# Gate and up matmuls moved into the last two channel tiles, and earlier loads with more slots for the output projection

## The chip, the cores and the metric

The kernel runs on the 8 cores of one Trainium2 chip. Each core takes two of the sixteen sequences and works alone. The metric is the device time of the slowest core, in microseconds (us). Engines are named as in the profile: PE (TensorE), PEld (its weight loads), DVE (VectorE), ACT (ScalarE), POOL (GpSimd) and SP (SyncE, which here only issues DMAs).

## What is computed

```python
xn = layernorm(x)                        # x: 16 x 2048 x 1024
x1, x2 = split(xn @ in_proj_w.T + b)     # 2048 channels each
u = silu(causal_conv4(x1) + conv_b)
h_t = dA * h_{t-1} + dB * u_t            # 16 states for each channel
y_t = sum_n C_n h_t                      # a recurrence over 2048 steps
s = (y * silu(x2)) @ out_proj_w.T + out_b
g = silu((silu(xn @ wg.T) * (xn @ wu.T)) @ wd.T)   # hidden size 3072
out = x + s * g
```

## The kernel before

A core has 4096 tokens. The work runs in stages, and each engine has its own instruction list, written by hand. Within a list everything is in order; between engines there are semaphore waits. The token-normalised input lies transposed in SBUF (`xnt`) for all stages up to the second-last.

**Channel tiles.** The 2048 channels are 16 tiles i of 128. A tile is worked off in eight steps `st`. In each step PE does one block of the recurrence as a Toeplitz product (`toeplitz`, L477, read out by DVE in L768), one block of outputs (`outputs`, L535 and L542, read out by ACT in L651), in the first steps the convolution of the next tile (L491, L497; read out by ACT, `u_evac`), and two input-projection groups as fillers (`in_proj`, L460, 8 matmuls each). `fillers(i)` says which: the eight `x1` groups of tile i+2 at steps 0 to 3, then the eight `x2` groups of tile i at steps 4 to 7. The last two tiles, 14 and 15, have no tile i+2; they get only their `x2`, one group a step from step 0 on. ACT reads an `x2` group into `sx2` (L633) only when DVE has gated the tile before (`gating`, L789, in step 1, after the transposition `y_transpose`, L784, in step 0), since `sx2` is a single buffer. The gated tile goes to DRAM (`xg_dr`, SP, L348).

**Feed-forward.** Four blocks `nb` of 1024 tokens. In each, 24 hidden tiles `mh`: gate and up, two groups of 8 matmuls each (L589). ACT reads out a gate group (L703), DVE an up group, multiplying the two into `hid` (L888). Then 16 groups of 24 matmuls (`f2`, L599) by `wd`; ACT puts their silu into one of four slots of `gst` (L712) and SP stores the slot to `g_dr` (L386). Both PE banks `ps_g` alternate between successive groups. Weight slabs come through four slots, loaded by POOL (L416), which also loads `wd` (L423), after the last gated tile is stored, and at the end of the last gate and up stage `wout` (L429).

**Output projection (stage e).** 32 groups q of 128 tokens, two halves of 16 matmuls (L612), from `wout` and the gated input `xgc`, loaded in 8 pieces s of 512 tokens through two slots. DVE adds the bias (L900), multiplies by `g` (`gin`, three slots, L904) and adds `x` (`xo`, three slots, L907). SP, in one list, waits for q, stores it (L393), sometimes loads an `xgc` piece (L357), then loads `xo` (L364, after the store of its slot has landed) and `gin` (L370) for q+3.

Before the last block's stores SP issues both first `xgc` pieces and the first three `xo` and `gin`:

```python
            for nb in range(NB):
                if nb == NB - 1:
                    ...
                    load_xgc(0)
                    load_xgc(1)
                    for q in range(3):
                        load_xo(q)
                        load_gin(q)
                for tt in range(8):
                    for half in range(2):
                        ...
                        e.wait_ge(act_evac, taken["f2", nb, tt, half])
                        e.dma_start(out=g_dr[...], in_=gst[...]).then_inc(g_out[k % 4], 16)
```

Of the kernel before, what the change touches and what calls it, by code (L numbers as in the profile page):

```python
# [20 lines left out]
NK = D // 128  # L21
# [17 lines left out]
NE = 24  # L39
PACK = (("b1s", 32), ("convws", 64), ("cns", 8), ("ktab", NE))  # L40
# [5 lines left out]
def fillers(i):  # L46

    x2 = [("x2", i, p) for p in range(NP)]
    if i + 2 < NI:
        both = [("x1", i + 2, p) for p in range(NP)] + x2  # L50
        return {(st, k): both[2 * st + k] for st in range(8) for k in range(2)}
    return {(st, 0): x2[st] for st in range(8)}


def gemm_order():

    for p in range(NP):
        yield ("x1", 0, p)
        yield ("x1", 1, p)
    for i in range(NI):  # L60
        at = fillers(i)
        for st in range(8):
            for k in range(2):
                if (st, k) in at:
                    yield at[st, k]
    for nb in range(NB):
        for mh in range(NH):
            for p in range(2):
                yield ("gate", nb, mh, p)
            for p in range(2):  # L70
                yield ("up", nb, mh, p)
        for tt in range(8):
            for half in range(2):
                yield ("f2", nb, tt, half)
    for q in range(NQ):
        for half in range(2):
            yield ("e", q, half)
# [27 lines left out]
def slab_order():  # L105
# [3 lines left out]
    for i in range(NI):  # L109
        if i + 2 < NI:  # L110
            yield ("x1", i + 2)
        yield ("x2", i)
    for nb in range(NB):
        for mh in range(NH):
# [4 lines left out]
def build_nc():  # L119
# [23 lines left out]
    with ExitStack() as es:  # L143
# [62 lines left out]
        gin = wsl[:, 0:3072]  # L206
# [46 lines left out]
        xgc_in = [sem("xgc_in%d" % k) for k in range(2)]  # L253
        xo_in = [sem("xo_in%d" % k) for k in range(3)]
        gin_in = [sem("gin_in%d" % k) for k in range(3)]
        eg_done = sem("eg_done")
        ex_done = sem("ex_done")
        y_out = [sem("y_out%d" % k) for k in range(3)]
# [24 lines left out]
        wout = xnt[:, 0:16384]  # L283

        def xgc(s):
            return xnt[:, 16384 + 8192 * (s % 2):16384 + 8192 * (s % 2 + 1)]
# [23 lines left out]
        def sync_program(e):  # L310
# [43 lines left out]
            def load_xgc(s):  # L354
                if s >= 2:
                    e.wait_ge(gemm_done, no["e", 4 * (s - 2) + 3, 1] + 1)
                e.dma_start(out=xgc(s).rearrange("p (k t) -> p k t", k=NI),  # L357
                            in_=xg_dr[:, :, 512 * s:512 * (s + 1)].rearrange("k p t -> p k t")).then_inc(xgc_in[s % 2], 16)

            def load_xo(q):  # L360
                if q >= 3:
                    e.wait_ge(y_out[q % 3], 64 * (q // 3))
                for r in range(4):
                    e.dma_start(out=xo[32 * r:32 * r + 32, 1024 * (q % 3):1024 * (q % 3 + 1)],  # L364
                                in_=x_rows[4 * q + r]).then_inc(xo_in[q % 3], 16)

            def load_gin(q):
                if q >= 3:
                    e.wait_ge(eg_done, 2 * (q - 2))
                e.dma_start(out=gin[:, 1024 * (q % 3):1024 * (q % 3 + 1)], in_=g_dr[q]).then_inc(gin_in[q % 3], 16)  # L370

            for nb in range(NB):
                if nb == NB - 1:
                    for k in range(4):
                        e.wait_ge(g_out[k], 16 * 4 * nb)
                    e.wait_ge(gemm_done, no["up", nb, NH - 1, 1] + 1)
                    load_xgc(0)
                    load_xgc(1)
                    for q in range(3):
                        load_xo(q)  # L380
                        load_gin(q)
                for tt in range(8):
                    for half in range(2):
                        k = 2 * tt + half
                        e.wait_ge(act_evac, taken["f2", nb, tt, half])
                        e.dma_start(out=g_dr[8 * nb + tt, :, 512 * half:512 * (half + 1)],  # L386
                                    in_=gst[:, 512 * (k % 4):512 * (k % 4 + 1)]).then_inc(g_out[k % 4], 16)
            for k in range(4):
                e.wait_ge(g_out[k], 16 * 4 * NB)
            for q in range(NQ):  # L390
                e.wait_ge(ex_done, 2 * (q + 1))
                for r in range(4):
                    e.dma_start(out=out_rows[4 * q + r],  # L393
                                in_=xo[32 * r:32 * r + 32, 1024 * (q % 3):1024 * (q % 3 + 1)]).then_inc(y_out[q % 3], 16)
                if q % 4 == 3 and q // 4 + 2 < NP:
                    load_xgc(q // 4 + 2)
                if q + 3 < NQ:
                    load_xo(q + 3)
                    load_gin(q + 3)
            for k in range(3):  # L400
                e.wait_ge(y_out[k], 64 * len(range(k, NQ, 3)))

        def gpsimd_program(e):
# [14 lines left out]
            first = slab_no["gate", 0, 0]  # L418
# [3 lines left out]
            for k in range(NH):  # L422
                e.dma_start(out=wd[:, 1024 * k:1024 * (k + 1)], in_=wdt[k]).then_inc(wd_in, 16)  # L423
                load_slab(first + 4 + k)
            for w in range(first + 4 + NH, len(slabs)):
                load_slab(w)
            e.wait_ge(gemm_done, no["up", NB - 1, NH - 1, 1] + 1)
            for k in range(NI):
                e.dma_start(out=wout[:, 1024 * k:1024 * (k + 1)], in_=woutt[k]).then_inc(wo_in, 16)  # L429

        def tensor_program(e):
# [22 lines left out]
            def in_proj(key):  # L454
# [4 lines left out]
                for k in range(NK):  # L459
                    ins = e.matmul(ps[:, :], w[:, 128 * k:128 * (k + 1)],  # L460
                                   xnt[:, TOK * k + 512 * p:TOK * k + 512 * (p + 1)],
                                   start=(k == 0), stop=(k == NK - 1))
# [101 lines left out]
            for i in range(NI):  # L564
                at = fillers(i)
                more = i + 1 < NI
                for st in range(8):
                    if more or st < 7:
                        toeplitz(*next_toep(i, st))
                    for k in range(2):  # L570
# [6 lines left out]
                        if (st, k) in at:  # L577
                            in_proj(at[st, k])
                    outputs(i, st)

            for nb in range(NB):
                for mh in range(NH):
                    for what in ("gate", "up"):
                        w = slab_ready((what, nb, mh))
                        for p in range(2):
                            ps = bank_free((what, nb, mh, p))
                            for k in range(NK):
                                lo = TOK * k + 1024 * nb + 512 * p
                                ins = e.matmul(ps[:, :], w[:, 128 * k:128 * (k + 1)], xnt[:, lo:lo + 512],  # L589
                                               start=(k == 0), stop=(k == NK - 1))  # L590
                            ins.then_inc(gemm_done, 1)
# [13 lines left out]
            for q in range(NQ):  # L605
                s, r = divmod(q, 4)
                if r == 0:
                    e.wait_ge(xgc_in[s % 2], 16 * (s // 2 + 1))
                for half in range(2):
                    ps = bank_free(("e", q, half))  # L610
                    for k in range(NI):
                        ins = e.matmul(ps[:, :], xgc(s)[:, 512 * k + 128 * r:512 * k + 128 * (r + 1)],  # L612
                                       wout[:, 1024 * k + 512 * half:1024 * k + 512 * (half + 1)],
# [3 lines left out]
        def scalar_program(e):  # L617
# [4 lines left out]
            def in_proj(key):  # L622
# [7 lines left out]
                else:  # L630
                    if i >= 1:
                        e.wait_ge(gate_done, i)
                    e.activation(sx2[:, 512 * p:512 * (p + 1)], ps, AF.Silu,  # L633
                                 bias=packed["b1s"][:, NI + i:NI + i + 1]).then_inc(act_evac, 1)

# [46 lines left out]
            for i in range(NI):  # L682
                at = fillers(i)
                more = i + 1 < NI
                for st in range(8):
                    for k in range(2):
# [4 lines left out]
                        if (st, k) in at:  # L691
                            in_proj(at[st, k])
                    y_evac(i, st)
            for nb in range(NB):
                for mh in range(NH):
                    for p in range(2):
                        ps = take(("gate", nb, mh, p))
                        n = NH * nb + mh
                        if n >= 2:
                            pb, pm = divmod(n - 2, NH)  # L700
                            e.wait_ge(dve_evac, taken["up", pb, pm, p])
                        lo = 1024 * (n % 2) + 512 * p
                        e.activation(gat[:, lo:lo + 512], ps, AF.Silu, scale=cns[:, 2:3]).then_inc(act_evac, 1)  # L703
                if nb == 0:
                    e.wait_ge(xg_out, 16 * NI)
                for tt in range(8):
                    for half in range(2):
                        ps = take(("f2", nb, tt, half))
                        k = 2 * tt + half
                        if 16 * nb + k >= 4:  # L710
                            e.wait_ge(g_out[k % 4], 16 * (4 * nb + k // 4))
                        e.activation(gst[:, 512 * (k % 4):512 * (k % 4 + 1)], ps, AF.Silu,  # L712
                                     scale=cns[:, 2:3]).then_inc(act_evac, 1)

        def vector_program(e):
# [69 lines left out]

            def gating(i):
# [67 lines left out]
            for i in range(NI):  # L854
                more = i + 1 < NI
# [20 lines left out]
            y_transpose(NI - 1)  # L876
            gating(NI - 1)
            for nb in range(NB):
                for mh in range(NH):
                    n = NH * nb + mh  # L880
                    for p in range(2):
                        key = ("up", nb, mh, p)
                        e.wait_ge(gemm_done, no[key] + 1)
                        e.wait_ge(act_evac, taken["gate", nb, mh, p])
                        if n == 8 and p == 0:
                            e.wait_ge(xg_out, 16 * NI)
                        lo = 1024 * (n % 2) + 512 * p
                        e.scalar_tensor_tensor(hid[:, 1024 * mh + 512 * p:1024 * mh + 512 * (p + 1)],  # L888
                                               ps_g[no[key] % 2][:, :], cns[:, 2:3], gat[:, lo:lo + 512],
                                               ALU.mult, ALU.mult).then_inc(dve_evac, 1)  # L890
            e.wait_ge(bob_in, 16)
            for q in range(NQ):
                for half in range(2):
                    n = 2 * q + half
                    t = eac[:, 512 * half:512 * (half + 1)]
                    cols = slice(1024 * (q % 3) + 512 * half, 1024 * (q % 3) + 512 * (half + 1))
# [3 lines left out]
                    e.tensor_tensor(t, ps_g[no["e", q, half] % 2][:, :], bob[:, 512 * half:512 * (half + 1)],  # L900
                                    ALU.add).then_inc(dve_evac, 1)
# [77 lines left out]
```

## Time and profile before

| what | value |
|---|---|
| time, median of 3 | 2196.99 us (2194.03 to 2198.82) |
| profiled execution | 2192.98 us |
| its span, slowest core (3) | 2191.1 us; the eight cores 2179.3 to 2191.1 |
| PE, DVE, ACT, POOL busy | 93%, 42%, 26%, 6% of the span |
| mean granted TensorE clock, core 3 | 0.969 |

The span runs from the first to the last instruction of a core; 1.9 us of the profiled execution lie outside it. The granted clock is the share of TensorE's full 2.4 GHz that it was given; it stands at 1.00 (2.4 GHz) or 0.50 (1.2 GHz), and values between are means over a stretch. PE's busy time counts matmuls in the pipeline; it doesn't say that they ran at the full clock.

### The profile page before, as it was taken

How to read it: one execution, taken by the hardware profiler on the slowest of the kernel's cores; microseconds unless marked ns; L12 is line 12 of the kernel's file. 1: busy time of each engine (PE TensorE's matmuls, PEld its weight loads, DVE VectorE, ACT ScalarE, POOL GpSimd, SP SyncE). 2: the span in 40 equal slices, each digit the busy share in tenths (PEclk: the TensorE clock that was granted, in tenths of full speed). 3: DMA queues.
4: the chain of work that ended last, by engine and by line, in shares of the span. 5: the costliest groups of instructions: out<-in, count | busy, mean ns of one | idle time of the engine just before them, and what ended most of it. 6: DMA issues, size and time to landing. Idle time of an engine off the chain costs nothing.

```text
span 2191.1 us, 41020 instructions; the slowest of 8 cores (2179.3 to 2191.1 us)
## 1 busy us (share of the span) xinstructions
PE 2032.5 (93%) x16512; PEld 994.4 (45%) x16512; DVE 922.7 (42%) x816; ACT 575.9 (26%) x855; POOL 139.7 (6%) x268
## 2 busy tenths in 40 slices
PE   2579999999999997899999999999999997799898
PEld 1345555555555553344444444444444443344333
DVE  6757777777777777322101220022101220045455
ACT  3444444444444443212112221112112220100000
POOL 0000000000000000121001110011001111000000
PEclk8789999999999998999999999999999999899988
DMA  9611111111111111595304551255304558247776
GB/s 217 160 38 35 34 39 38 35 39 54 34 39 38 34 39 45 105 151 82 54 27 70 77 77 32 42 77 77 61 27 63 77 77 160 68 129 205 221 210 198
DMA packets 92297, 180.05 MB, mean 82 GB/s; under 512 B 12626, under 2 KB 39506, under 8 KB 89938
## 3 DMA queue, kind: packets, MB, share of 16 engines
q0 software_dynamic: 38016, 69.22, 21.9%
q1 hardware_dynamic: 54100, 108.22, 17.0%
q8 instruction: 138, 2.26, 0.4%
q14 instruction: 43, 0.35, 0.0%
HBM read 201.51 MB, written 45.09 MB: 113 GB/s over the span
## 4 chain that ended last, share of the span: by engine, by line
PE 80%; DMA 7%; SPq 5%; DVE 3%; issue 3%; ACT 2%; DVEq 0%; ACTq 0%; POOL 0%; POOLq 0%
PE ps_g L589 30%; PE ps_g L460 20%; PE ps_g L599 14%; PE ps_y L497 5%; DMA out<-xo 3%; SPq L364 3%; PE ps_g L612 3%; DMA wsl<-g_dr 2%; PE ps_y L542 2%; PE ps_t L477 2%; PE ps_y L535 2%; PE ps_y L491 2%; SPq L393 1%; ACT xnt L673 1%; DMA xin<-x 1%
## 5 line engine op out<-in xcount | busy, mean ns | idle before, releaser
L589 PE MATMUL ps_g<-xnt,wsl 128*128 128x512 bf16 x3072 | 666.0, 380 | 6.8 <-DMA wsl<-wgr 5.2
L460 PE MATMUL ps_g<-xnt,wsl 128*128 128x512 bf16 x2048 | 490.1, 386 | 13.6 <-ACT xnt L673 10.3
L888 DVE SCALAR_TENSOR_TENSOR hid<-ps_g,pack_sb,gat 128x512 bf16<-128x512 f32 x192 | 144.1, 751 | 774.0 <-PE ps_g L589 774.0
L589 PEld LDWEIGHTS ps_g<-xnt,wsl 128*128 128x128 bf16 x3072 | 300.8, 98 | 371.1 <-issue 10.9
L768 DVE TENSOR_TENSOR tsb<-ps_t,pbf_sb 128x2048 bf16<-128x2048 f32 x128 | 293.1, 2290 | 196.7 <-PE ps_t L477 195.4
L599 PE MATMUL ps_g<-wd,hid 128*128 128x512 bf16 x1536 | 334.9, 381 | 29.7 <-ACT gst L712 25.0
L460 PEld LDWEIGHTS ps_g<-xnt,wsl 128*128 128x128 bf16 x2048 | 191.5, 99 | 225.0 <-issue 39.1
L703 ACT ACTIVATE gat<-ps_g,pack_sb 128x512 bf16<-128x512 f32 x192 | 132.0, 688 | 526.5 <-PE ps_g L589 526.5
L612 PE MATMUL ps_g<-xnt 128*128 128x512 bf16 x1024 | 234.8, 394 | 21.1 <-DVE eac L900 21.1
L599 PEld LDWEIGHTS ps_g<-wd,hid 128*128 128x128 bf16 x1536 | 150.6, 98 | 214.0 <-issue 35.4
L612 PEld LDWEIGHTS ps_g<-xnt 128*128 128x128 bf16 x1024 | 102.7, 101 | 152.9 <-issue 40.8
L497 PEld LDWEIGHTS ps_y<-diag,x1h 128*128 128x128 bf16 x2048 | 126.8, 99 | 22.5 <-issue 0.5
L497 PE MATMUL ps_y<-diag,x1h 128*128 128x128 bf16 x2048 | 136.9, 220 | 0.0
L633 ACT ACTIVATE sx<-ps_g,pack_sb 128x512 bf16<-128x512 f32 x128 | 88.0, 687 | 185.8 <-PE ps_g L460 165.2
L712 ACT ACTIVATE gst<-ps_g,pack_sb 128x512 bf16<-128x512 f32 x64 | 43.9, 687 | 334.5 <-PE ps_g L599 300.8
L628 ACT ACTIVATE x1h<-ps_g,pack_sb 128x512 bf16<-128x512 f32 x128 | 88.0, 687 | 161.4 <-PE ps_g L460 161.4
L900 DVE TENSOR_TENSOR eac<-ps_g,bob 128x512 f32<-128x512 f32 x64 | 44.1, 689 | 150.6 <-PE ps_g L612 150.6
L639 ACT ACTIVATE u_sb<-ps_y 128x512 bf16<-128x512 f32 x128 | 76.3, 597 | 88.5 <-PE ps_y L497 88.4
L416 POOL DMA_DIRECT2D wsl<-wgr x96 | 50.7, 528 | 594.8 <-PE ps_g L589 517.4
L551 PE MATMUL ps_y<-pbf_sb,xnb 128*128 128x128 bf16 x256 | 26.6, 275 | 62.2 <-DVE xnb L828 57.1
L651 ACT ACTIVATE y_sb<-ps_y 128x512 bf16<-128x512 f32 x128 | 76.5, 597 | 2.8 <-PE ps_y L542 1.6
L904 DVE TENSOR_TENSOR eac<-eac,wsl 128x512 f32<-128x512 f32 x64 | 44.3, 693 | 76.3 <-DMA wsl<-g_dr 69.0
(57 smaller groups left out, 952.4 us busy)
## 6 DMA issues: line engine op xcount, KB each, us to landing
wsl<-wgr POOLq DMA_DIRECT2D x96, 256.0 KB, 4.1
wsl<-wur POOLq DMA_DIRECT2D x96, 256.0 KB, 4.0
xin<-x SPq DMA_DIRECT2D x128, 128.0 KB, 4.2
xg_dr<-yt SPq DMA_DIRECT2D x16, 1024.0 KB, 3.9
xnt<-xg_dr SPq DMA_DIRECT2D x8, 2048.0 KB, 13.3
xo<-x SPq DMA_DIRECT2D x128, 128.0 KB, 3.3
out<-xo SPq DMA_DIRECT2D x128, 128.0 KB, 3.0
wsl<-winr POOLq DMA_DIRECT2D x32, 256.0 KB, 4.1
```

What stands on the lines that cost most here:

```text
L460: ins = e.matmul(ps[:, :], w[:, 128 * k:128 * (k + 1)], xnt[:, TOK * k + 512 * p:TOK * k + 512 * (p + 1)], start=(k == 0), stop=(k == NK - 1))
L497: ins = e.matmul(ps[:, 128 * c:128 * (c + 1)], x1_of(i)[:, lo:lo + 128], diag[:, dg:dg + 128], start=False, stop=(tap == 3), skip_group_ch ...
L589: ins = e.matmul(ps[:, :], w[:, 128 * k:128 * (k + 1)], xnt[:, lo:lo + 512], start=(k == 0), stop=(k == NK - 1))
L599: ins = e.matmul(ps[:, :], hid[:, 1024 * k + 128 * tt:1024 * k + 128 * (tt + 1)], wd[:, 1024 * k + 512 * half:1024 * k + 512 * (half + 1)] ...
L612: ins = e.matmul(ps[:, :], xgc(s)[:, 512 * k + 128 * r:512 * k + 128 * (r + 1)], wout[:, 1024 * k + 512 * half:1024 * k + 512 * (half + 1) ...
L628: e.activation(to, ps.rearrange("p (t b c) -> p b c t", t=16, b=BPC), AF.Identity, bias=packed["b1s"][:, i:i + 1]).then_inc(act_evac, 1)
L633: e.activation(sx2[:, 512 * p:512 * (p + 1)], ps, AF.Silu, bias=packed["b1s"][:, NI + i:NI + i + 1]).then_inc(act_evac, 1)
L639: e.activation(to, bank(("conv", i, k)).rearrange("p (c d) -> p d c", c=4), AF.Silu).then_inc(ring_act, 1)
L651: e.activation(to, bank(("y", i, st)).rearrange("p (s t) -> p t s", s=4), AF.Identity).then_inc(ring_act, 1)
L703: e.activation(gat[:, lo:lo + 512], ps, AF.Silu, scale=cns[:, 2:3]).then_inc(act_evac, 1)
L768: e.tensor_tensor(to, ps_t[:, :].rearrange("p (k t) -> p k t", t=L), by, ALU.mult).then_inc(tev_done, 1)
L888: e.scalar_tensor_tensor(hid[:, 1024 * mh + 512 * p:1024 * mh + 512 * (p + 1)], ps_g[no[key] % 2][:, :], cns[:, 2:3], gat[:, lo:lo + 512], ...
```

## The change

1. `fillers(14)` and `fillers(15)` put gate and up groups of hidden tiles 0, 1 (tile 14) and 2, 3 (tile 15) of token block 0 at steps 0 to 3, and the tile's `x2` groups at steps 4 to 7. The feed-forward of block 0 starts at hidden tile 4 (`gated_rest`). Slabs follow the new order. DVE reads out the moved up groups at the end of a step (`hid_evac`); it transposes and gates tile 15 after hidden tiles 4 and 5. POOL loads slabs up to hidden tile 10 before it waits for the last gated tile.
2. ACT issues the stores of `gst` and, in stage e, of the output. SP only loads.
3. `wout` is loaded during block 2's gate and up matmuls, into the columns of `xnt` of blocks 0 and 1; `xgc(0)` during block 2's f2, `xgc(1)` during the last f2, the third slot of `xgc` (in `wd`) after it. `xgc` has 3 slots, `gin` 6, `xo` 7, and stage e 4 PSUM banks.

```diff
 def fillers(i):
     x2 = [("x2", i, p) for p in range(NP)]
     if i + 2 < NI:
...
+        x1 = [("x1", i + 2, p) for p in range(NP)]
+    else:
+        first = 2 * (i + 2 - NI)
+        x1 = [(what, 0, mh, p) for mh in (first, first + 1) for what in ("gate", "up") for p in range(2)]
+    return {(st, k): (x1 + x2)[2 * st + k] for st in range(8) for k in range(2)}
+def gated_rest(nb):
+    return range(4 if nb == 0 else 0, NH)
...
+        def xgc(s, k):
+            lo = TOK * (k // 2) + 2048 + 1024 * (s % 3) + 512 * (k % 2)
+            return wd[:, 512 * k:512 * (k + 1)] if s % 3 == 2 else xnt[:, lo:lo + 512]
+        def e_bank(n):
+            return (ps_y[0], ps_y[1], ps_g[0], ps_g[1])[n % 4]
...
 # SP
+            for q in range(3):
+                load_xo(q)
+            e.wait_ge(gemm_done, no["up", NB - 2, NH - 1, 1] + 1)
+            load_xgc(0)
+            for k in range(4):
+                e.wait_ge(g_out[k], 16 * 4)
+            for q in range(2):
+                load_gin(q)
+            e.wait_ge(gemm_done, no["up", NB - 1, NH - 1, 1] + 1)
+            load_xgc(1)
+            for q in range(2, NGI):
+                load_gin(q)
+            e.wait_ge(gemm_done, no["f2", NB - 1, 7, 1] + 1)
+            for q in range(3, NXO):
+                load_xo(q)
+            load_xgc(2)
             for k in range(4):
                 e.wait_ge(g_out[k], 16 * 4 * NB)
             for q in range(NQ):
...
+                if q + NGI < NQ:
+                    load_gin(q + NGI)
+                if q + NXO < NQ:
+                    load_xo(q + NXO)
+                if q % 4 == 3 and q // 4 + 3 < NP:
+                    load_xgc(q // 4 + 3)
...
 # POOL
-            first = slab_no["gate", 0, 0]
+            first = slab_no["gate", 0, 9]
...
+            third = slab_no["gate", 2, 4]
             for w in range(first + 4 + NH, len(slabs)):
                 load_slab(w)
-            e.wait_ge(gemm_done, no["up", NB - 1, NH - 1, 1] + 1)
-            for k in range(NI):
-                e.dma_start(out=wout[:, 1024 * k:1024 * (k + 1)], in_=woutt[k]).then_inc(wo_in, 16)
+                k, r = divmod(w - third, 2)
+                if r == 0 and 0 <= k < NI:
+                    e.wait_ge(gemm_done, no["up", 1, NH - 1, 1] + 1)
+                    e.dma_start(out=wout(k), in_=woutt[k]).then_inc(wo_in, 16)
...
 # ACT, behind each f2 activation, and stage e
+                        e.wait_ge(act_evac, taken["f2", nb, tt, half])
+                        e.dma_start(out=g_dr[8 * nb + tt, :, 512 * half:512 * (half + 1)],
+                                    in_=gst[:, 512 * (k % 4):512 * (k % 4 + 1)]).then_inc(g_out[k % 4], 16)
+            for q in range(NQ):
+                e.wait_ge(ex_done, 2 * (q + 1))
+                for r in range(4):
+                    e.dma_start(out=out_rows[4 * q + r], in_=xo_of(q)[32 * r:32 * r + 32, :]).then_inc(y_out[q % NXO], 16)
...
 # DVE, at the end of each step of a channel tile, and in the feed-forward
+                    for k in range(2):
+                        if at[st, k][0] == "up":
+                            hid_evac(at[st, k])
-            y_transpose(NI - 1)
-            gating(NI - 1)
             for nb in range(NB):
-                for mh in range(NH):
...
+                for mh in gated_rest(nb):
...
+                    if nb == 0 and mh == 4:
+                        y_transpose(NI - 1)
+                    if nb == 0 and mh == 5:
+                        gating(NI - 1)
```

## Rows read from the trace of the kernel before

**Rows 1.** Windows by stage, core 3; the first line names the columns.
```profile
core 3: us, PE busy (x) PEld busy (x) DVE busy (x) ACT busy (x) POOL busy (x), PEclk, DMA share, GB/s
767.58:814.77 47.19, 47.16 (x668) 25.82 (x665) 35.14 (x18) 22.20 (x35) 1.01 (x3) 1.00 0.16 40
814.77:860.66 45.89, 35.42 (x608) 21.26 (x601) 34.42 (x17) 16.82 (x28) 0.80 (x2) 0.93 0.10 30
860.66:892.13 31.47, 24.36 (x376) 10.64 (x376) 22.38 (x9) 9.31 (x16) 0.25 (x2) 0.89 0.15 43
892.13:1067.15 175.02, 168.24 (x776) 75.37 (x768) 41.84 (x49) 33.76 (x50) 37.98 (x72) 0.98 0.78 117
1067.15:1151.36 84.21, 83.04 (x385) 37.68 (x386) 0.75 (x1) 10.32 (x15) 0.53 (x1) 1.00 0.10 28
1151.36:1317.13 165.77, 165.76 (x768) 74.95 (x766) 35.31 (x47) 33.71 (x49) 24.80 (x47) 1.00 0.53 75
1817.10:1928.97 111.87, 85.75 (x385) 38.23 (x386) 0.75 (x1) 10.20 (x15) 8.44 (x16) 0.88 0.53 114
1928.97:2184.63 255.66, 234.59 (x1024) 102.55 (x1022) 128.82 (x189) 0.69 (x1) 0.00 (x0) 0.94 0.71 203
2184.63:2191.10 6.47, 0.00 (x1) 0.00 (x0) 2.08 (x3) 0.00 (x0) 0.00 (x0) 0.67 0.33 87
```

**Rows 2.** Waits from 810 to 915: total us, times, longest us.
```profile
ACT sx L633 <- DVE yt L789: 20.6, 2, 11.2
...
PE ps_y L491 <- ACT u_sb L639: 7.6, 1, 7.6
...
PE ps_t L477 <- DVE tsb L768: 6.0, 7, 3.6
...
PE ps_g L589 <- DMA wsl<-wgr: 5.2, 1, 5.2
```

**Rows 3.** Timeline of tile 13's last step and of the last tiles: start, duration.
```profile
810.21 0.40 PE L477 MATMUL ps_t<-vm,w_sb 32*128 32x256 bf16 x8
810.80 2.29 DVE L768 TENSOR_TENSOR tsb<-ps_t,pbf_sb 128x2048 bf16<-128x2048 f32 x1 [0.96 <-PE ps_t L477]
...
814.77 0.40 PE L477 MATMUL ps_t<-vm,w_sb 32*128 32x256 bf16 x8
...
817.57 4.43 DVE L784 STREAM_TRANSPOSE yt<-y_sb 128x4096 bf16<-128x4096 bf16 x1
...
824.10 2.27 DVE L789 TENSOR_TENSOR yt<-yt,sx 128x4096 bf16<-128x4096 bf16 x1
...
906.32 0.75 DVE L888 SCALAR_TENSOR_TENSOR hid<-ps_g,pack_sb,gat 128x512 bf16<-128x512 f32 x1 [5.00 <-PE ps_g L589]
```

**Rows 4.** Timeline of the last f2 stage.
```profile
1820.65 32.57 SPq L364 DMA_DIRECT2D xo<-x  x4
...
1861.33 13.96 SPq L386 DMA_DIRECT2D g_dr<-gst  x6
1873.63 1.27 ACT L712 ACTIVATE gst<-ps_g,pack_sb 128x512 bf16<-128x512 f32 x2 [33.65 <-DMA g_dr<-gst]
...
1874.46 5.73 PE L599 MATMUL ps_g<-wd,hid 128*128 128x512 bf16 x14 [24.96 <-ACT gst L712]
```

**Rows 5.** Waits in stage e, from 1929 on.
```profile
DVE eac L904 <- DMA wsl<-g_dr: 69.0, 22, 8.7
...
PE ps_g L612 <- DVE eac L900: 21.1, 5, 6.2
```

**Rows 6.** Chain that ended last and timeline, in stage e.
```profile
1928.97 27.64 PE ps_g L612 x128
...
1938.48 1.73 SPq L393 DMA_DIRECT2D out<-xo  x4
```

**Rows 7.** Windows of 10 us while both big loads and stores run.
```profile
1830.00:1840.00 10.00, 10.00 (x48) 4.52 (x47) 0.00 (x0) 1.38 (x2) 0.00 (x0) 1.00 1.07 199
...
2030.00:2040.00 10.00, 10.00 (x48) 4.38 (x47) 3.97 (x6) 0.00 (x0) 0.00 (x0) 1.00 0.99 300
```

**Rows 8.** DMA issues: count, KB each, median us to landing.
```profile
xnt<-xg_dr SPq DMA_DIRECT2D x8, 2048.0 KB, 13.3
```

More of the change, by code:

```diff
@@ L39 @@
 NE = 24
+NXO = 7
+NGI = 6
 PACK = (("b1s", 32), ("convws", 64), ("cns", 8), ("ktab", NE))
@@ L109, in slab_order @@
     for i in range(NI):
-        if i + 2 < NI:
-            yield ("x1", i + 2)
-        yield ("x2", i)
+        seen = set()
+        for key in fillers(i).values():
+            name = key[:2] if key[0] in ("x1", "x2") else key[:3]
+            if name not in seen:
+                seen.add(name)
+                yield name
     for nb in range(NB):
-        for mh in range(NH):
+        for mh in gated_rest(nb):
             yield ("gate", nb, mh)
@@ L354, in load_xgc @@
             def load_xgc(s):
[L355 to L358, printed above, removed]
+                if s >= 3:
+                    e.wait_ge(gemm_done, no["e", 4 * (s - 3) + 3, 1] + 1)
+                part = xg_dr[:, :, 512 * s:512 * (s + 1)]
+                if s % 3 == 2:
+                    to = wd[:, 0:512 * NI].rearrange("p (k t) -> p k t", k=NI)
+                    for h in range(2):
+                        e.dma_start(out=to[:, 8 * h:8 * h + 8, :],
+                                    in_=part[8 * h:8 * h + 8].rearrange("k p t -> p k t")).then_inc(xgc_in[2], 16)
+                else:
+                    lo = 2048 + 1024 * (s % 3)
+                    to = xnt[:, :].rearrange("p (k t) -> p k t", k=NK)
+                    for h in range(2):
+                        e.dma_start(out=to[:, :, lo + 512 * h:lo + 512 * (h + 1)],
+                                    in_=part.rearrange("(k h) p t -> h p k t", h=2)[h]).then_inc(xgc_in[s % 3], 16)
@@ L367, in load_gin @@
             def load_gin(q):
[L368 to L387, printed above, removed]
+                if q >= NGI:
+                    e.wait_ge(eg_done, 2 * (q - NGI + 1))
@@ L390, in sync_program @@
             for q in range(NQ):
[L391 to L401, printed above, removed]
+                if q + NGI < NQ:
[4 more added lines that the diff above has]
+                    load_xgc(q // 4 + 3)
+            for k in range(NXO):
+                e.wait_ge(y_out[k], 64 * len(range(k, NQ, NXO)))
         def gpsimd_program(e):
@@ L461, in in_proj, with gated @@
                                    xnt[:, TOK * k + 512 * p:TOK * k + 512 * (p + 1)],
+                                   start=(k == 0), stop=(k == NK - 1))
+                ins.then_inc(gemm_done, 1)
+            def gated(key):
+                what, nb, mh, p = key
+                w = slab_ready((what, nb, mh))
+                ps = bank_free(key)
+                for k in range(NK):
+                    lo = TOK * k + 1024 * nb + 512 * p
+                    ins = e.matmul(ps[:, :], w[:, 128 * k:128 * (k + 1)], xnt[:, lo:lo + 512],
                                    start=(k == 0), stop=(k == NK - 1))
@@ L576, in tensor_program @@
                             states(i + 1, k)
-                        if (st, k) in at:
+                        if at[st, k][0] in ("x1", "x2"):
                             in_proj(at[st, k])
+                        else:
+                            gated(at[st, k])
                     outputs(i, st)
             for nb in range(NB):
-                for mh in range(NH):
+                for mh in gated_rest(nb):
                     for what in ("gate", "up"):
-                        w = slab_ready((what, nb, mh))
                         for p in range(2):
[L586 to L591, printed above, removed]
+                            gated((what, nb, mh, p))
                 if nb == 0:
```

111 lines of the change are left out of this document (65 added, 46 removed).

## Prediction

> **What bounds the kernel now.** I began with the windows by stage [rows 1]. They show where PE, busy 93% of the span, is not. In tile 13 and in the gate and up stage of block 1 it is full (47.16 of 47.19 us, 165.76 of 165.77) at the full clock of 2.4 GHz (1.00). It is not full in four stretches: tile 14 (35.42 of 45.89 us), tile 15 (24.36 of 31.47), the last f2 (85.75 of 111.87, where block 0's f2 takes 84.21 in all) and stage e, which takes 255.66 us. In each of them the granted clock is below 1.00 too, so some of what counts as busy ran at 1.2 GHz. Only what fills these holes can shorten the kernel.
>
> Then the waits. In tiles 14 and 15 ACT stands 20.6 us in two waits for DVE's gating, with an `x2` group before it that belongs to step 0 [rows 2]; behind it, in ACT's list, stands the read-out of the convolution, and PE waits 7.6 us for that. At the start of the feed-forward PE waits 5.2 us for a gate slab. In the last f2, the timeline shows SP 32.57 us in issuing four loads of `xo`, the stores of `gst` behind them, ACT 33.65 us without a free slot and PE 24.96 us without a bank [rows 4]. In stage e DVE waits 69.0 us in 22 waits for `gin`, and with only two banks PE waits 21.1 us for DVE [rows 5]; the rest of the stage's loss is the clock (0.94).
>
> **Change, part by part.**
>
> *Fillers in tiles 14 and 15.* 16 groups leave the feed-forward of block 0. A hidden tile is 165.77 / 24 = 6.907 us [rows 1]. Block 0 has 20 left, 138.1 us, where the stage with 24 took 175.02: -36.9. This holds if its 9.2 us of stalls go (175.02 - 165.77). They came from slabs queued in POOL behind the last gated tile's store; POOL now loads slabs up to hidden tile 10 first, and asks for that store some 34 us into the stage. DVE's transposition (4.43) stands now behind hidden tile 4: it would run from 7.8 to 12.2 us of the stage, and the next up group is complete at 5 x 1.73 + 2 x 1.73 = 12.1, so it costs 0.1 at most. `wd` comes one for one with slabs as before, where PE ran through at a DMA share of 0.78 [rows 1].
>
> The groups cost time where they land. Tile 14 becomes what tile 13 is, with the same 16 groups: 47.19 instead of 45.89, +1.3. DVE reads out four up groups more (0.75 each [rows 3]), 3 us onto 35.14 of 47.19; this lies beside PE.
>
> Tile 15 has no convolution. Its step is like step 7 of tile 13, which has a Toeplitz product, two groups and outputs: 814.77 - 810.21 = 4.56 us [rows 3]. Eight of these without the last Toeplitz product (0.36) are 36.1. Then DVE's order: read-out of the Toeplitz product in step 0 until 2.9 us, transposition until 7.3, the next read-out (2.29) until 9.6, gating (2.27) until 11.9, and only now the first up group of step 1, until 12.6. PE has finished step 1 at 9.1, waits to 9.6 for the Toeplitz buffer, and at 9.9 wants the bank that this up group holds: 3.2 us of waiting in all. In the other steps DVE has 2.29 + 1.5 us in 4.56. So 39.3 instead of 31.47: +7.8. Bounds: no wait, 36.1; or such a wait in each of the four steps with gate and up, 48.9. I take one wait, as the order in DVE's list gives only one. The `x2` groups now come in steps 4 to 7, after the gating; the 20.6 us of ACT's waits go.
>
> Part 1: -36.9 + 1.3 + 7.8 = -27.8.
>
> *Stores of `gst` by ACT, bulk loads elsewhere.* In SP's list a store could wait behind loads; ACT's list has none. ACT per f2 group: 0.69 (1.27 for two) and an issue, for which I have no row on ACT; SP's stores cost 1.73 / 4 = 0.43 each [rows 6], and 13.96 / 6 = 2.3 in the crowd [rows 4]. PE's group takes 84.21 / 16 = 5.26, so 1.1 to 3.0 us of ACT are hidden under it; above 5.26 they aren't. The last f2 then takes 84.2 instead of 111.87: -27.7. Beside it now come only one `xgc` and four `gin`, 3 MB, and no `wout`. That goes into block 2's slab stream, 16 loads among 48, where the DMA engines are 0.53 busy [rows 1]; block 0 carried half as many loads again. If a slab came late there, it would cost like the 5.2 us of rows 2.
>
> *More slots in stage e.* PE's own time is 1024 matmuls at 27.64 / 128 = 0.2159 us [rows 6] = 221.1. What the transfers allow: the stage moved 203 GB/s x 255.66 us = 51.9 MB, and nearly as much is left (three `gin` of 0.26 MB come earlier). In 221 us this is 235 GB/s. Six `xgc` of 2.10 MB [rows 8] fall in the first 24 of 32 groups; there 39.3 MB / 221 us = 178, and 2.10 MB in 4 x 6.91 us = 76, so 254 GB/s. The trace shows 300 at a DMA share of 0.99 in this stage and 199 at 1.07 while `wout` is cast on the way [rows 7]. Stage e has no casts any more, so I take the first. A piece of `xgc` is now asked for 9 groups ahead (62 us), `xo` and `gin` 7 and 6 (41 us and more), against 13.3 us for a piece to land. DVE has 6 x 0.69 us of work in 6.91, and with four banks PE runs on through 10 us of DVE's waiting. The ACT list does nothing else in stage e, so four issues a group (1.7 us) are hidden. I leave 1.5 us for a start with 16 `xo` issues in the way: 222.6, -33.1. Bounds: 221.1, and 255.66 if the rate stays at 203 GB/s. The tail of 6.47 us behind the last matmul [rows 1] keeps its three DVE operations and its store.
>
> Sum: -27.8 - 27.7 - 33.1 = -88.6. The profiled execution took 2192.98, so 2104.4; it lies 4.0 below the median of the runs shown, and on that basis the forecast is **2108**.
>
> On the stores, the Trainium skill (DMA: Bandwidth & Descriptors, section "Issuing engines are not separate DMA queues") speaks against part 2: transfers started from several engines run on the same 16 DMA engines, and starting them from another saves only the issuing engine's time. By that rule the last f2 would keep its stall, and the sum would be 27.7 us less; by rows 4 what was late was not the transfer but the issue, SP being held 32.57 us ahead of it, so the rule's own exception is the whole gain.
>
> **Rivals.**
>
> *Transfers bound stage e.* For it: DMA share 0.71 over 255.66 us, which is 0.82 over 222, and loads and stores now meet more often. Against it: the slices at 300 GB/s, and that each stall in before lasts only as long as one `xgc` piece. At 220 GB/s the stage is 236, in all 2121; at the old rate 2141. It begins below 235 GB/s.
>
> *New waits in the tiles.* DVE's in-order list makes PE wait for a bank in all four steps of tile 15: +9.6, and some clock, 2118 to 2122. For it: PE waits 6.0 us in 7 waits for the Toeplitz read-out already [rows 2]. Against: only step 1 has 6.7 us of transposition and gating ahead of it.
>
> *The stores don't come free of the loads.* The 3 MB of loads that are left beside the last f2 hold ACT's stores as long as before: PE's 24.96 us and its slow restart stay, 2136. Against: the stall needed more than four slots' time (21 us), and 3 MB at 200 GB/s are 15.
>
> *Slower: ACT held in its own issues.* ACT is in order; if a store's issue holds it, the next bank is not read. It happens in all 64 f2 groups. SP's worst is 32.57 / 4 = 8.1 us [rows 4]; then a group takes 0.69 + 8.1 = 8.8 instead of 5.26, 3.6 x 64 = 228 us, in all 2336. It decides from an issue of 5.26 - 0.69 + 88.6 / 64 = 6.0 us on. Against: stores cost 0.43 where nothing is queued, and ACT's list holds 128 KB at a time.
>
> **How the numbers follow.** The forecast has 0.64, with its own range of 2100 to 2117 (2104 if PE never waits in tile 15 and stage e, less the 4 us between profile and median; upward 9 us, a third of any one of the three parts). Transfers as the bound 0.13, new waits 0.12, stores not free 0.07, ACT held 0.03, nothing of it all 0.01. The range 2100 to 2126 takes in the forecast, the new waits and the nearer half of the transfers' case, which is 0.8. The bound that counts as no change is 0.2%, 4.4 us, about what a measurement of this kernel can tell: faster 0.96, same 0.01, slower 0.03.
>
> **What would show it.** Tile 14 at 47 us and tile 15 at 39, one wait of about 3 us on DVE in its step 2, no ACT wait for gating above 2 us; block 0's gate and up at 138 from hidden tile 4 on, without a slab wait; ACT's `gst` waits for PE only, and the last f2 at 84; stage e at 221 to 225 with a clock of 1.00 and DVE waiting for PE, not for `gin`. The forecast is wrong if DVE still waits for `gin` or `xo` by more than 10 us at a time (the banks' cover), if a slab or `wd` comes late in block 0, or if ACT's issue takes microseconds.

## The result and the profile after

The changed kernel takes 2105.6 us in the median, the kernel before 2197.9: ratio 0.9586 (95% interval 0.9567 to 0.9605), by which it is 91 us less. The forecast was 2108. In some executions the cores of one die show a lower granted clock and the time is longer; the ratios and ranges here and below leave those out, which leaves 2105.1 to 2106.6 us after and 2194.0 to 2198.8 before. The profiled execution took 2105.83 us, its slowest core is core 1, 2104.3 us.

The windows by stage of the changed kernel, cut as in [rows 1]; block 0's f2 and block 1's gate and up are left out:

```profile
core 1: us, PE busy (x) PEld busy (x) DVE busy (x) ACT busy (x) POOL busy (x), PEclk, DMA share, GB/s
768.90:816.10 47.20, 47.17 (x665) 25.86 (x664) 35.14 (x18) 22.19 (x35) 1.01 (x2) 1.00 0.16 40
816.10:863.25 47.15, 47.13 (x665) 25.85 (x666) 37.37 (x21) 19.48 (x31) 2.62 (x6) 1.00 0.27 52
863.25:902.00 38.75, 35.93 (x433) 16.28 (x434) 25.11 (x13) 12.45 (x20) 2.30 (x6) 1.00 0.30 63
902.00:1042.40 140.40, 138.48 (x640) 62.30 (x640) 35.83 (x41) 28.22 (x42) 33.61 (x64) 1.00 0.91 142
...
1792.40:1876.65 84.25, 83.07 (x386) 37.72 (x386) 0.75 (x1) 10.30 (x15) 0.00 (x0) 1.00 0.23 61
1876.65:2097.68 221.03, 221.02 (x1025) 100.00 (x1022) 130.83 (x189) 0.69 (x1) 0.00 (x0) 1.00 0.82 232
2097.68:2104.30 6.62, 0.00 (x0) 0.00 (x0) 2.08 (x3) 0.00 (x0) 0.00 (x0) 0.85 0.29 79
```

PE is full in tile 14 and in stage e; it is idle for 2.8 us in tile 15, 1.9 in block 0 and 1.2 at the start of each f2. The granted clock is 1.00 (2.4 GHz) in each of these stages up to the last matmul. Tile 14 takes 47.15 us (45.89 before), tile 15 38.75 (31.47), block 0's gate and up 140.40 (175.02), the last f2 84.25 (111.87), stage e 221.03 (255.66). These changes sum to -88.3. The span fell by 86.8; the slowest core is another one, and its tile 13 starts 1.3 us later.

PE's waits from 816 to 1045 (total us, times, longest), and below them those of stage e for DVE; PE itself has none there. L509 is now the line of the gate and up matmuls, L861 DVE's read-out of an up group, L643 f2, L831 the Toeplitz read-out; L662 and L976 to L982 are stage e:

```profile
PE ps_g L509 <- DVE hid L861: 2.3, 1, 2.3
PE ps_g L509 <- DMA wsl<-wgr: 1.9, 1, 1.9
PE ps_g L643 <- DVE hid L861: 1.2, 1, 1.2
PE ps_t L525 <- DVE tsb L831: 0.5, 1, 0.5
...
DVE eac L976 <- PE ps_y L662: 118.5, 32, 86.9
DVE eac L976 <- PE ps_g L662: 33.1, 32, 1.4
DVE eac L979 <- DVE eac L976: 11.4, 64, 0.5
```

Against [rows 2] the waits for gating and the 7.6 us behind them are gone. Against [rows 5] DVE waits for PE in stage e and no longer for a transfer (the longest of these waits, 86.9 us, is the last f2, before stage e begins). What is left in the tiles is the one wait that DVE's order was forecast to make. The timeline shows it in tile 15, step 2 (L868 is the gating):

```profile
872.18 2.27 DVE L868 TENSOR_TENSOR yt<-yt,sx 128x4096 bf16<-128x4096 bf16 x1
872.51 0.40 PE L525 MATMUL ps_t<-vm,w_sb 32*128 32x256 bf16 x8 [0.48 <-DVE tsb L831]
874.37 1.40 DVE L861 SCALAR_TENSOR_TENSOR hid<-ps_g,pack_sb,gat 128x512 bf16<-128x512 f32 x2
874.52 0.32 SPq L378 DMA_DIRECT2D xg_dr<-yt  x1
875.26 3.61 PE L509 MATMUL ps_g<-xnt,wsl 128*128 128x512 bf16 x16 [2.35 <-DVE hid L861]
```

### The profile page after: what moved, and what is told of

Same layout as the page of the kernel before. It is cut to its first block, busy times and chain, and to the rows that moved or that the text cites. A ratio compares the mean times of both kernels' runs of the same rounds, so it can differ in the third digit from the quotient of the medians.

```text
span 2104.3 us, 41235 instructions; the slowest of 8 cores (2095.2 to 2104.3 us)
## 1 busy us (share of the span) xinstructions
PE 2010.1 (96%) x16512; PEld 988.4 (47%) x16512; DVE 924.5 (44%) x816; ACT 576.8 (27%) x855; POOL 139.6 (7%) x268
## 3 DMA queue, kind: packets, MB, share of 16 engines
q1 hardware_dynamic: 38868, 83.04, 14.5%
## 4 chain that ended last, share of the span: by engine, by line
PE 93%; DMA 2%; DVE 2%; ACT 1%; issue 1%; SPq 0%; DVEq 0%; ACTq 0%; POOLq 0%
PE ps_g L509 31%; PE ps_g L498 21%; PE ps_g L643 16%; PE ps_y L545 5%; PE ps_g L662 5%; PE ps_y L662 5%; PE ps_y L590 2%; PE ps_y L583 2%; PE ps_t L525 2%; PE ps_y L539 2%; DMA xin<-x 1%; PE ps_y L554 1%; ACT xnt L733 1%; DMA wsl<-wgr 1%; DVE bst L898 0%
## 5 line engine op out<-in xcount | busy, mean ns | idle before, releaser
L509 PE MATMUL ps_g<-xnt,wsl 128*128 128x512 bf16 x3072 | 665.9, 379 | 4.2 <-DVE hid L861 2.3
L861 DVE SCALAR_TENSOR_TENSOR hid<-ps_g,pack_sb,gat 128x512 bf16<-128x512 f32 x192 | 144.1, 751 | 754.4 <-PE ps_g L509 754.3
L509 PEld LDWEIGHTS ps_g<-xnt,wsl 128*128 128x128 bf16 x3072 | 299.7, 98 | 365.0 <-issue 6.3
L831 DVE TENSOR_TENSOR tsb<-ps_t,pbf_sb 128x2048 bf16<-128x2048 f32 x128 | 293.1, 2290 | 194.6 <-PE ps_t L525 193.1
L643 PE MATMUL ps_g<-wd,hid 128*128 128x512 bf16 x1536 | 332.2, 379 | 4.9 <-DVE hid L861 4.9
L643 PEld LDWEIGHTS ps_g<-wd,hid 128*128 128x128 bf16 x1536 | 150.0, 98 | 187.0 <-issue 6.7
L599 PE MATMUL ps_y<-pbf_sb,xnb 128*128 128x128 bf16 x256 | 26.1, 272 | 63.4 <-DVE xnb L907 57.4
L662 PE MATMUL ps_g<-xnt 128*128 128x512 bf16 x384 | 84.8, 379 | 0.0
L662 PE MATMUL ps_y<-xnt 128*128 128x512 bf16 x384 | 84.8, 379 | 0.0
L812 DVE TENSOR_TENSOR vm<-f_sb,e_sb 128x2048 bf16<-128x2048 f32 x32 | 72.9, 2282 | 3.2 <-ACT xnt L733 3.2
L976 DVE TENSOR_TENSOR eac<-ps_y,bob 128x512 f32<-128x512 f32 x32 | 22.1, 692 | 118.5 <-PE ps_y L662 118.5
```

What stands on the lines that cost most here:

```text
L643: ins = e.matmul(ps[:, :], hid[:, 1024 * k + 128 * tt:1024 * k + 128 * (tt + 1)], wd[:, 1024 * k + 512 * half:1024 * k + 512 * (half + 1)] ...
L662: ins = e.matmul(e_bank(n)[:, :], xgc(s, k)[:, 128 * r:128 * (r + 1)], wout(k)[:, 512 * half:512 * (half + 1)], start=(k == 0), stop=(k == ...
L831: e.tensor_tensor(to, ps_t[:, :].rearrange("p (k t) -> p k t", t=L), by, ALU.mult).then_inc(tev_done, 1)
```

## The experiments

All twelve, with the ratio to the kernel before and its interval; stage e is the time from its first matmul's start to its last one's end, from the timelines of the profiled execution: on its slowest core, and as the mean of its eight cores.

| run | ratio | interval | stage e, us: slowest core | mean |
|---|---|---|---|---|
| the kernel before | 1 | | 255.8 | 253.0 |
| the change | 0.9586 | 0.9567 to 0.9605 | 221.2 | 221.2 |
| e1 fillers only | 0.9895 | 0.9864 to 0.9926 | 259.5 | 256.5 |
| e2 no fillers | 0.9722 | 0.9704 to 0.9739 | 221.2 | 221.2 |
| e3 kernel before, ACT stores gst | 0.9877 | 0.9861 to 0.9892 | 257.5 | 257.7 |
| e4 changed, SP stores gst | 0.9583 | 0.9566 to 0.9600 | 221.2 | 221.2 |
| e5 three xo and gin slots | 0.9615 | 0.9542 to 0.9688 | 235.8 | 227.1 |
| e6 two banks | 0.9566 | 0.9493 to 0.9638 | 221.2 | 221.2 |
| e7 SP stores the output | 0.9618 | 0.9576 to 0.9661 | 223.1 | 221.5 |
| e8 two xgc slots | 0.9600 | 0.9523 to 0.9678 | 235.5 | 227.2 |
| e9 stage e as before | 0.9800 | 0.9754 to 0.9846 | 272.7 | 266.3 |
| e10 the same, ACT stores the output | 0.9668 | 0.9613 to 0.9722 | 249.6 | 241.0 |
| e11 three slots, two banks | 0.9636 | 0.9583 to 0.9690 | 240.5 | 231.2 |
| e12 three more edits | 0.9524 | 0.9480 to 0.9568 | 221.2 | 221.2 |

**Fillers alone, and all but the fillers.** e1 takes from the diff everything on `fillers`, `gated_rest` and `hid_evac`, with POOL's `first`, and nothing else; e2 is the changed kernel with that taken back.

> Only the fillers (gate and up groups of hidden tiles 0 to 3 in tiles 14 and 15, POOL's slabs and DVE's order with them) are put into the kernel before. By the sum: tile 14 +1.3, tile 15 +7.8, block 0 -36.9, so 27.8 us less than the kernel before, about 2169; block 0's gate and up at 138 to 141 us, the last f2 still 112, stage e still 255. Rival, that what is won is given back: the transfers that stall the last f2 and stage e are then only waited for longer, and the time is within 10 us of the kernel before.

> The changed kernel with the fillers taken back (tiles 14 and 15 and POOL's order as in the kernel before); stores, loads and slots as changed. By the sum: -27.7 and -33.1, so 60.8 us less than the kernel before, about 2136, and with the run of the fillers alone the two add up to the whole change within 4 us. Rival, that the parts overlap: the two together give clearly more or less than the whole.

e2's executions took 2133.5 to 2136.7 us, as forecast. e1's lie between 2168.6 and 2177.5; the ratio gives -23 us with an interval of -16 to -30. In its profile block 0's gate and up run in one piece, while stage e got 4 us longer (3.5 in the mean of the cores; in e3 the mean grew by 4.7, and no run shows why):

```profile
899.10 138.25 PE ps_g L482 x640
```

The two together give -84, the whole -91: not within the 4 us expected, but e1's interval covers the difference. e2 shows something beside it. Without the fillers, the early `xo` loads meet `wd` and the slabs at the start of block 0, and PE waits 8.65 us for one slab, where before it was 5.2 [rows 2]:

```profile
906.82 7.87 SPq L401 DMA_DIRECT2D xo<-x  x12
...
918.07 4.96 PE L506 MATMUL ps_g<-xnt,wsl 128*128 128x512 bf16 x16 [8.65 <-DMA wsl<-wgr]
```

This wait is 6.2 to 9.1 us on e2's eight cores and 4.1 to 6.6 in the kernel before, so the fillers may be worth more in the changed kernel (29 us, against e2) than alone (23); e1's interval reaches to 30, so the times don't settle it. No gain was given back in a later stage beyond those 4 us.

**The store of `gst`, from both sides.** e3 moves it to ACT and leaves every load where it was; e4 moves it back to SP behind the loads that the change leaves there.

```diff
 # e3, kernel before: SP loses the loop of gst stores, ACT gets it behind its activation
+                        e.wait_ge(act_evac, taken["f2", nb, tt, half])
+                        e.dma_start(out=g_dr[...], in_=gst[...]).then_inc(g_out[k % 4], 16)
 # e4, changed kernel: the reverse; SP, before the stores of the last block
+                if nb == NB - 1:
+                    e.wait_ge(gemm_done, no["up", NB - 1, NH - 1, 1] + 1)
+                    load_xgc(1)
+                    for q in range(2, NGI):
+                        load_gin(q)
```

> The kernel before with one edit: ACT issues the stores of gst, SP's loads stay where they are (two pieces of xgc, three xo, three gin and wout all at the start of the last f2). If the stall was the store's place in SP's list, the last f2 falls from 112 to 84 to 90 us and the time by 22 to 28, to 2170 to 2176. Rival, after the Trainium skill's rule that transfers started from several engines share the same DMA engines: the stores crawl among 13 MB of loads, ACT still waits for a slot, the last f2 stays above 100 us and the time within 10 us of the kernel before.

> The changed kernel with the stores of gst back in SP's list, behind the loads that the change leaves there (xgc(1) and four gin at the start of the last f2). If fewer loads alone were enough, 3 MB pass in 15 us, before the four slots are used up at 21 us, and the time stays at 2105 to 2108 with the last f2 at 84 to 86. Rival, that the move to ACT is what removes the stall: the last f2 at 95 to 112 and the time at 2116 to 2133.

e3 measured 2169.0 us (-27; the theory had 2170 to 2176): its last f2 runs in one piece, 83.04 us. Its timeline has SP held in the loads as in [rows 4], and ACT's stores next to it, each issued in 0.33 us:

```profile
1821.93 31.62 SPq L364 DMA_DIRECT2D xo<-x  x1
1825.54 0.69 ACT L706 ACTIVATE gst<-ps_g,pack_sb 128x512 bf16<-128x512 f32 x1 [9.28 <-PE ps_g L593]
1826.30 0.33 ACTq L709 DMA_DIRECT2D g_dr<-gst  x1
```

e4's executions took 2103.1 to 2105.9 us, the changed kernel's time. SP's first store starts 2.8 us after the result is ready (1802.68 against 1799.87), and ACT, with four slots, never waits for it:

```profile
1793.63 8.96 SPq L409 DMA_DIRECT2D wsl<-g_dr  x4
...
1799.18 0.69 ACT L777 ACTIVATE gst<-ps_g,pack_sb 128x512 bf16<-128x512 f32 x1 [9.29 <-PE ps_g L652]
1802.68 23.47 SPq L430 DMA_DIRECT2D g_dr<-gst  x6
```

So the last f2 needs only one of the two, the stores' move to ACT or the lighter loads; done together, the second brings nothing. The Trainium skill (DMA: Bandwidth & Descriptors, "Issuing engines are not separate DMA queues") says that another issuing engine saves only the issuing time, which it calls usually small beside the transfer. Both traces agree that this time is what is saved: in e3 a single issue took 31.62 us, which is not small, and in e4 SP's issues delayed the first store by 2.8 us, which cost nobody a wait.

**Stage e, one edit back at a time.**

```diff
 # e5
-NXO = 7
-NGI = 6
+NXO = 3
+NGI = 3
 # e6, with the waits on the bank two halves back
-            return (ps_y[0], ps_y[1], ps_g[0], ps_g[1])[n % 4]
+            return ps_g[n % 2]
 # e7, SP's loop; ACT's goes
             for q in range(NQ):
+                e.wait_ge(ex_done, 2 * (q + 1))
+                for r in range(4):
+                    e.dma_start(out=out_rows[4 * q + r], in_=...).then_inc(y_out[q % NXO], 16)
 # e8: slots s % 2, a piece asked for at
+                if q % 4 == 3 and q // 4 + 2 < NP:
+                    load_xgc(q // 4 + 2)
```

> The changed kernel with three slots each for xo and gin, as before; three xgc slots, four banks, stores on ACT stay. If looking ahead is what stage e gained by, DVE waits for gin again at each xgc piece: stage e at 235 to 256 and the time 2120 to 2140. Rival, that the stores' place in SP's list was the cause and slots are not needed: stage e at 221 to 225 and the time within 4 us of the changed kernel (2105.6).

> The changed kernel with two PSUM banks in stage e, as before. If the loads are in time, DVE needs 2.1 of the 3.45 us of a half and two banks do: stage e at 221 to 223, the time within 4 us of 2105.6. Rival, that the four banks carry part of the gain by covering late loads: DVE waits of microseconds reach PE and the time is 2110 to 2125.

> The changed kernel with the output's stores back in SP's list, ahead of the loads for gin six and xo seven groups on; all slots and banks as changed. If slots are what counts, the wait for a store's landing (some 4 us of the 6.9 of a group) is covered by 41 us of look-ahead: within 4 us of 2105.6. Rival, that the stores held the loads back: SP falls behind by the landing of the stores while xgc is under way, DVE waits for gin, 2112 to 2135.

> The changed kernel with two slots for xgc, as before, each piece asked for four groups before its use instead of eight. A piece landed in 13.6 us in the changed kernel, four groups are 27.6 us: within 4 us of 2105.6, unless the list in front of the piece is late. Rival, that the third slot carries the gain: PE waits for xgc itself at 3 to 6 of the pieces, 2112 to 2140.

The intervals of these four are wide, since the kernel before scattered beside them (2194.6 to 2207.9); the executions themselves tell more. e6's took 2104.0 and 2105.0 us: two banks do when the loads are in time. e5's took 2114.8 and 2115.9, between theory and rival: of the 33 us that the forecast put under "more slots", 10 come back when the `xo` and `gin` slots alone go. Its waits show that DVE still stands for `gin` (25.4 + 22.5 us) and `xo`, and that PE, with four banks, waits for 9.7 of it. Behind two of PE's waits the granted clock is 0.57 and 0.68, and 16 matmuls take 6.24 and 5.30 us instead of 3.62; that makes up most of the rest of the 14.6 us that this core's stage e grew by:

```profile
DVE eac L979 <- DMA cb<-g_dr: 25.4, 3, 10.7
DVE eac L979 <- DMA wsl<-g_dr: 22.5, 2, 11.3
DVE xo L982 <- DMA xo<-x: 15.3, 10, 3.3
...
PE ps_g L662 <- DVE eac L976: 9.7, 4, 3.7
```

e7's took 2112.2 to 2118.1, the rival's range and 7 to 13 us more than the changed kernel. PE is nearly in time (223.1), but the end is late: its last matmul ends at 2095.3, the span at 2113.9, a tail of 18.6 us instead of 6.6. SP issues each store and each load, and at the end DVE waits for `gin` that SP sent late; SP itself never waits there for a `gin` slot:

```profile
2095.40 1.72 SPq L404 DMA_DIRECT2D hid<-x  x4
2096.01 0.69 DVE L978 TENSOR_TENSOR eac<-eac,cb 128x512 f32<-128x512 f32 x1 [2.90 <-DMA cb<-g_dr]
...
2097.21 1.77 SPq L432 DMA_DIRECT2D out<-hid  x4
...
2099.07 0.38 SPq L409 DMA_DIRECT2D cb<-g_dr  x1
```

e8's took 2109.6 to 2118.6, so that the third slot is worth 4 to 13 us, badly settled; in its profile PE waits for `xgc` itself, 9.0 us in two waits on the slowest core and 1.3 to 5.1 on the others. That is the rival's wait, at fewer pieces than it had.

**Stage e from the other end.** These four edits stand in for each other, so I put all of stage e back (e9) and then the output's stores alone to ACT (e10); e11 is e5 with two banks.

> The changed kernel with stage e as in the kernel before: three slots for xo and gin, two for xgc, two banks, SP storing the output and then loading in the old order; fillers, early wout and first loads, and ACT's gst stores stay. Theory: what stage e gained lies in these edits, so all of the 33 us come back: stage e at 250 to 258, the time 2134 to 2142. Rival: most of the gain came from what else is moved away from the start of stage e; then it stays below 2120.

> The same with one edit: ACT stores the output. Theory: SP's list is the bound of stage e as before (a store's four issues 1.7 us, its landing some 3.5, four loads of xo 1.7, gin 0.4: over 7 of the 6.9 us of a group, so that nothing makes up for an xgc piece); without the stores' issues SP has 1.7 us a group to catch up, and more than half of the gain comes back without any slot: 2112 to 2122. Rival: look-ahead is what counts, 2130 to 2140.

> The changed kernel with three slots for xo and gin and with two banks. With four banks DVE waited 48 us for gin and PE lost only some 10 of it. If the banks were the cover, PE now waits for DVE by 20 to 40 us: 2125 to 2140. Rival: it is xgc's and the stores' place that keeps the waits short, and two banks do: 2112 to 2120.

e9 measured 2156.0 us, 50 above the changed kernel and above the range expected: all of the 33 comes back, and 17 more. e10 measured 2128.7 (2122.8 to 2132.8, between theory and rival), so moving four stores a group from one list to the other is worth 27 us, more than half of these 50, without any slot. e11's executions took 2117.6 to 2121.5, near the rival: the two further banks are worth 2 to 7 us where slots are few (against e5). DVE's waits for `gin`, 107 us in e9, are 41 in e10:

```profile
DVE eac L969 <- DMA cb<-g_dr: 73.9, 18, 11.5
DVE eac L969 <- DMA wsl<-g_dr: 33.0, 8, 10.1
...
DVE eac L970 <- DMA cb<-g_dr: 25.1, 4, 9.2
DVE eac L970 <- DMA wsl<-g_dr: 15.7, 2, 8.3
```

The stores didn't land sooner by the move: the median from issue to landing is 3.2 us in e9 and 4.2 in e10, the longest 9.4 and 11.7. So what it freed is time in SP's list. The chain from e9 is then, by the mean stage e of the cores: 266.3, stores to ACT 241.0, a third xgc slot (and loads in the new order) 231.2, four banks 227.1, the slots for `xo` and `gin` 221.2. By the last step PE is full. This is one order of the steps, and the shares hang on it: e7 has all the slots and banks with the stores on SP, and it too is some 40 us below e9, with the delay that is left behind the last matmul. No run puts the `xo` and `gin` slots alone into e9.

Why SP's list was the bound is to be read from its own timeline in the kernel before, around the first piece of `xgc` in stage e:

```profile
1945.45 1.86 SPq L393 DMA_DIRECT2D out<-xo  x4
1949.22 1.77 SPq L364 DMA_DIRECT2D xo<-x  x4
1951.09 0.37 SPq L370 DMA_DIRECT2D wsl<-g_dr  x1
1952.36 2.07 SPq L393 DMA_DIRECT2D out<-xo  x4
...
1961.11 0.39 SPq L357 DMA_DIRECT2D xnt<-xg_dr  x1
...
1968.70 1.76 SPq L393 DMA_DIRECT2D out<-xo  x4
1978.11 1.71 SPq L364 DMA_DIRECT2D xo<-x  x4
...
1980.38 1.77 SPq L393 DMA_DIRECT2D out<-xo  x4
...
1987.07 1.77 SPq L393 DMA_DIRECT2D out<-xo  x4
...
1993.81 1.92 SPq L393 DMA_DIRECT2D out<-xo  x4
...
2027.87 1.78 SPq L393 DMA_DIRECT2D out<-xo  x4
```

A round is store, landing, `xo`, `gin`: from 1945.45 to 1951.46 it takes 6.0 us of the 6.91 that PE needs for a group, not the 7 that I had expected. With one piece of `xgc` in flight the store of 1968.70 has landed only by 1978.1. From there the list runs without a pause, and its rounds take 6.69 and 6.74 us, so it makes up only 0.2 us a group before the next piece comes, four groups on. Four rounds with a piece, from 1993.81 to 2027.87, take 34.1 us, where PE needs 27.6 for four groups.

**A faster version.** e12 takes the three kinds of wait that PE still has from tile 14 on in the changed kernel.

```diff
 # DVE: gating of tile 14 in step 2 of tile 15
-                    if st == 1 and i >= 1:
+                    if st == (1 if more else 2) and i >= 1:
 # SP: the first three xo behind block 2's up matmuls
-            for q in range(3):
-                load_xo(q)
             e.wait_ge(gemm_done, no["up", NB - 2, NH - 1, 1] + 1)
+            for q in range(3):
+                load_xo(q)
             load_xgc(0)
 # PE: f2 starts on the first half of the last up group
-                e.wait_ge(dve_evac, taken["up", nb, NH - 1, 1])
+                e.wait_ge(dve_evac, taken["up", nb, NH - 1, 0])
                 for tt in range(8):
                     for half in range(2):
                         ps = bank_free(("f2", nb, tt, half))
+                        if tt == 4 and half == 0:
+                            e.wait_ge(dve_evac, taken["up", nb, NH - 1, 1])
```

> The changed kernel with three edits where its trace still shows PE waiting: tile 15 gates tile 14 in step 2 instead of 1, behind the up groups of step 1 (2.8 us of waits); the first three xo are loaded after block 2's up matmuls instead of in block 0 beside wd (slab wait 1.9 us); each f2 waits at its start only for the first half of the last up group (1.2 us in each of four blocks). If these waits are on the path, 2 + 1.9 + 4.7 = 8 to 9 us less than the changed kernel, 2096 to 2099. Rival: the waits move on to the next in line (DVE's Toeplitz read-out in tile 15, the second bank in f2): 2101 to 2105.

Its executions took 2094.6 to 2095.6 us, ratio 0.9524 to the kernel before: 10 us under the changed kernel and about 1 below the range expected. Its trace has no slab wait and no f2 wait for DVE any more, and the wait in tile 15 is the short one for the Toeplitz buffer:

```profile
871.56 0.40 PE L525 MATMUL ps_t<-vm,w_sb 32*128 32x256 bf16 x8 [0.48 <-DVE tsb L833]
```

## Why the prediction was right, and where it was not

- *Tile 14 as tile 13*: 47.19 forecast, 47.15 measured.
- *Tile 15 with one wait*: 39.3 forecast, 38.75 measured; the wait 3.2 forecast, 0.48 + 2.35 = 2.83 measured, for the two releasers named. The other three steps with gate and up, the upper bound, made none.
- *Block 0 without its stalls*: 138.1 forecast, 140.40 measured. The step that failed is "block 0's gate and up at 138, without a slab wait", and a late slab was one of the forecast's own signs of being wrong: I looked at `wd` beside the slabs, not at the 12 `xo` loads that the change puts there too. They are issued from 925.14 on; the slab asked for beside them, at 926.82, came 1.86 us late, and PE's wait for it began at 936.64, before the first `wd` load at 937.70. Six of the eight cores show such a wait, of 0.5 to 2.1 us. In e1, which has no `xo` loads there, and in e12, which moves them away, no core has one. Part 1 came to 47.15 + 38.75 + 140.40 - 252.38 = -26.1 instead of -27.8. The changed kernel's rows, from the timelines of SP, POOL and PE:

```profile
925.14 7.65 SPq L404 DMA_DIRECT2D xo<-x  x12
926.82 0.53 POOL L452 DMA_DIRECT2D wsl<-wgr  x1 [2.93 <-PE ps_g L509]
937.70 0.54 POOL L459 DMA_DIRECT2D wd<-wdt  x1
938.50 103.84 PE L509 MATMUL ps_g<-xnt,wsl 128*128 128x512 bf16 x480 [1.86 <-DMA wsl<-wgr]
```

- *The last f2*: 84.2 forecast, 84.25 measured. But the forecast's reason was ACT's stores; the lighter loads stood beside them, and only its argument against a rival (3 MB pass in 15 us, the four slots last 21) gave them an effect of their own. e3 and e4 show that either suffices.
- *Stage e*: 222.6 forecast, 221.03 measured; 232 GB/s at a DMA share of 0.82, where 235 were worked out. The size was right. The reason was half of it: the part was called "more slots", and the move of the output's stores to ACT stood in it only as issuing time that is hidden. Taken back alone, the slots cost 10 us (e5) and the stores' move 7 to 13 (e7); put in first, the move was worth 27 of 50 (e10). The banks, which I counted as cover, cost nothing in e6 and hid 2 to 7 us where loads were late (e5 against e11). An `xgc` piece is asked for eight groups ahead, not the nine of the forecast; nothing hung on it.
- *The basis*: the sum gave 2104.4 on the profiled execution, and I added the 4.0 us by which that execution lay below the median before. The profiled execution after, 2105.83, lies at its median; without the addition the forecast would have been 1.2 us off. That it is so near is in part luck: block 0 came 2.3 us long, stage e 1.6 and tile 15 0.6 short.
- *Rivals*: the transfers did not bound stage e, ACT's issues of `gst` stores took 0.33 us (the longest of an output store 2.56) and not 6.0, and nothing ended on the slower side. The price of that rival was read wrongly: of SP's 32.57 us for four issues one took 30.28, so they were not 8.1 each.

Open: why e9's stage e is 17 us longer than that of the kernel before (13 in the mean). One difference is that a piece of `xgc` is loaded as two transfers of 1 MB, and behind the first three such pieces SP was held 10.45, 5.00 and 3.98 us in issuing four `xo` loads, where the kernel before shows 2.58, 1.71 and 1.94. No run isolates it.

## What to carry to other kernels

When an in-order list issues both stores and loads, add up one round of it, landing waits included, against the time of a group: a list at 6.0 to 6.7 of 6.9 us has no room for one large load, and more buffers can then leave the delay for the end (e7's tail of 18.6 us). Test such edits from both ends, one taken back and one put in alone, since edits that cover for each other each look cheap to remove (here 0 to 13 us each of 50). And look at what the change's own early loads now run beside: here 12 small loads made a weight slab 1.9 us late.

## What the runs showed of the hardware that I had not expected

- An issuing engine that is held doesn't hold another: behind two `xgc` pieces that it had issued itself, SP took 31.62 us to issue one load of 128 KB, while ACT issued stores of the same size in 0.33 us each (e3).
- With stores on ACT beside loads on SP single transfers take longer to land and the whole is faster: in the median 4.6 to 4.9 us for an output store and 7.5 to 7.6 for a `gin` in the changed kernel, 2.6 to 2.7 and 3.5 to 4.3 with both in SP's list (e7, 7 to 13 us slower).
